# Attention with q normed like k, unnormalised probabilities, and the inverse sums applied to the transposed values

## The chip, the cores and the metric

One core of a Trainium2 chip runs the whole program. The metric is the device time of one execution in microseconds (us), median of several runs. A profile is one more execution, recorded by the hardware.

## The reference

One transformer layer in fp32 on x of 4 x 1024 x 512: attention, then a mixture of experts with 64 experts (top 8 of 4 of 8 expert groups) and a shared MLP. The change touches attention alone:

```python
q = _rmsnorm((x @ wq).reshape(b, s, H, DK), q_norm_w).transpose(0, 2, 1, 3)   # H = 16, DK = 128
latent = x @ w_kv_down                                                        # 128 wide
v = (latent @ wv).reshape(b, s, H, DK).transpose(0, 2, 1, 3)
k = concatenate([rope(latent @ w_k_rope), latent @ w_k_nope])                 # 64 + 64 per head
q = concatenate([rope(q[..., :64]), q[..., 64:]])
k = _rmsnorm(k, k_norm_w)
scores = where(causal, einsum('bhqd,bhkd->bhqk', q, k) / sqrt(DK), min)
out = einsum('bhqk,bhkd->bhqd', softmax(scores), v) @ wo
x = x + out
```

with `_rmsnorm(x, w) = x * rsqrt(mean(x*x) + 1e-6) * w`, x normalised by a layer norm before it, and s = 1024 positions.

## The kernel before

A block prepares the weights (it multiplies wv and wo per head, and splits fp32 weights into a high and a low part). Then a loop runs over the 4 batches: `attend`, and `route`, which routes tokens and computes the shared MLP. After it, `experts` runs the 64 experts. An fp32 product is made of three fp32r matmuls (`mm3`, lines 89 to 94: high x high, high x low, low x high), so every operand of a product is stored as a high part (a copy by ScalarE) and a low part (a subtraction by VectorE).

`attend` keeps the residual `acc` (8 tiles of 128 rows x 512) in SBUF and works through 8 groups of two heads (`PAIR`). A group has 16 steps, n = 8h + t for head h and query tile t. All engines run an unrolled `body` of the 16 steps, in the order written; semaphores order them against each other. In step n:

- TensorE: `score` for step n+2 into psS (two buffers); at odd n `values` for a pair u of query tiles (latent^T x probabilities, 128 x 256, result already transposed); `rows` (t = 0 to 7 in steps 0 to 7: output rows of the group before); `project` (q and k of the next group, tiles 0 to 7 in steps 6 to 13); `turn` (four transposes that turn q and k of one head and two tiles, at even steps, `TURN_AT`); `turn_probs(n)` (t+1 transposes of probs into psT).
- VectorE: `row_max(n+2)` (reduction on PSUM, negated) and the product `bias` of it with the inverse norm of q (line 656); `low_values` (line 667), `add_rows` (681), `sum_squares`, `low_turned` (641, 643), `low_probs(n)` (676), `invert(n+2)` (661), and in steps 9 and 13 `rms` (first estimate of the inverse norms, with the integer shift of line 627), in steps 10 and 14 `rotate` (rope).
- ScalarE: `high_values` (548), `copy_proj` (square and copy, 520 and 523), `high_turned` (531, 532), `high_probs(n)` (561), `exp(n+2)` (541).
- GpSimd: `norm_p(n+2)` (490: probabilities times the inverse of their sum), newton steps for the inverse norms (462), `norm_k` (470), and scattering of some token slots (482).

q is not normed: its inverse norm is the scale of the exponential,

```python
nc.scalar.activation(probs[n % 4][:, 0:(t + 1) * P], psS[:, n % 2, 0:(t + 1) * P], ACT.Exp,
                     bias=bias[:, n % 4:n % 4 + 1], scale=rn[:, t, n // TILES:n // TILES + 1], ...)
```

`values`, `rows`, `project` and `turn` take the two banks of psX in turn: `BANK_OF` gives each task of the group a bank alternately in the order above, and `free[k]` is the semaphore value that says that bank k is free (the last engine that reads it is done). `turn_probs(n)` waits for `normed`, and for `pT_low` of the step before, which frees psT. `turn` of tiles 0 and 4 waits for `rope_done` and `k_normed` (lines 780 to 782).

## Time and profile before

| | us |
|---|---|
| median of 3 runs | 3832.36 (3830.39 to 3840.53) |
| profiled execution: own time | 3842.6 |
| profiled execution: span | 3840.8 |
| attention of the first batch, from the load of its weights to the last add_rows | 130.7 to 780 |
| TensorE busy in that stretch | 569.5 |
| VectorE busy in that stretch | 500.7 |
| ScalarE busy in that stretch | 331.0 |
| GpSimd busy in that stretch | 279.9 |
| experts (third part of the program), from about | 3250 to the end |

Attention takes some 649 us of each batch's 760. The own time is what the device reports, the span runs from the first to the last instruction. Idle time in the table's stretch is what is left of 649.3 us.

### The profile page before, as it was taken

The page shows a single profiled execution, that of the slowest core. Times are in us where ns is not written, and L with a number is a line of the kernel's source. Part 1 is how long each engine was busy: PE and PEld are TensorE (multiplying, and loading weights), DVE is VectorE, ACT ScalarE, POOL GpSimd, SP SyncE. Part 2 cuts the span into 40 slices and gives each one's busy share as a digit, 9 for nine tenths or more (in the row PEclk, how much of TensorE's full clock was granted, in tenths as well). Part 3 has the DMA queues.
Part 4 walks back from the last instruction along what each step waited for, and adds up shares of the span by engine and source line. Part 5 has one row for each costly group of instructions (what it writes and reads, how often), then busy time and mean ns, then how long its engine had stood idle before and what let it go on. Part 6 is the DMA issues. An engine that isn't in the chain of part 4 may idle for free. (4 is left out here: it accounts for less than half of the span.)

```text
span 3840.8 us, 66916 instructions
## 1 busy us (share of the span) xinstructions
PE 3203.6 (83%) x20388; PEld 2751.5 (72%) x20388; DVE 2736.9 (71%) x5874; ACT 1703.7 (44%) x3768; POOL 1721.1 (45%) x2236
## 2 busy tenths in 40 slices
PE   3499899876988998769889987698899871999998
PEld 1388788765887887658878876588788760888786
DVE  2477877766777777667777776677777762777775
ACT  2355555513554555135545551355455510555554
POOL 0144444423444444234444442344444426677776
PEclk6699999967999999779999997799999975999999
DMA  8400100021000010210000002100000022999997
GB/s 281 146 26 25 38 25 36 12 75 62 26 29 35 25 36 12 75 62 26 28 35 25 36 12 75 62 26 29 34 25 36 12 75 70 230 243 243 242 244 171
DMA packets 171855, 288.01 MB, mean 75 GB/s; under 512 B 27200, under 2 KB 104896, under 8 KB 161584
## 3 DMA queue, kind: packets, MB, share of 16 engines
q1 hardware_dynamic: 118544, 199.91, 15.0%
q0 software_dynamic: 38400, 67.36, 9.1%
q10 hardware_dynamic: 14752, 18.88, 1.4%
q8 instruction: 69, 1.13, 0.1%
q14 instruction: 90, 0.74, 0.1%
HBM read 212.60 MB, written 73.58 MB: 75 GB/s over the span
## 5 line engine op out<-in xcount | busy, mean ns | idle before, releaser
L490 POOL TENSOR_TENSOR probs<-probs,rinv 128x128 f32<-128x128 f32 (+7 forms) x512 | 586.4, 1145 | 1149.5 <-DVE rinv L661 1149.5
L541 ACT ACTIVATE probs<-psS,bias,rn 128x128 f32<-128x128 f32 (+7 forms) x512 | 432.7, 845 | 194.8 <-DVE bias L656 192.9
L561 ACT ACTIVATE pT<-bank 128x512 fp32r<-128x512 f32 (+3 forms) x768 | 354.0, 502 | 177.0 <-PE bank L815 175.6
L676 DVE TENSOR_TENSOR pT<-bank,pT 128x512 fp32r<-128x512 f32 (+3 forms) x768 | 400.5, 548 | 39.8 <-ACT pT L561 37.6
L92 PE MATMUL bank<-pT,lat 128*128 128x256 f32 (+1 forms) x1280 | 393.0, 307 | 28.6 <-DVE acc L681 22.2
L815 PE MATMUL bank<-ident,probs 128*128 128x128 f32 x2304 | 346.7, 278 | 78.8 <-DVE pT L676 78.8
L649 DVE TENSOR_REDUCE nmax<-psS 128x1 f32<-128x128 f32 (+7 forms) x512 | 383.0, 748 | 2.7 <-PE psS L800 2.7
L93 PE MATMUL bank<-pT,lat 128*128 128x256 f32 (+1 forms) x1280 | 384.0, 300 | 0.0
L94 PE MATMUL bank<-pT,lat 128*128 128x256 f32 (+1 forms) x1280 | 382.7, 299 | 0.0
L92 PE MATMUL bank<-wqk,xnT 128*128 128x256 f32 x1024 | 304.0, 297 | 57.4 <-DVE attnT L667 42.5
L815 PEld LDWEIGHTS bank<-ident,probs 128*128 128x128 f32 x2304 | 268.1, 142 | 112.2 <-DVE pT L676 99.3
L520 ACT ACTIVATE sq<-bank 128x512 f32<-128x512 f32 x256 | 153.2, 598 | 378.9 <-PE bank L94 369.8
L92 PE MATMUL psS<-kT,qT 128*128 128x512 f32 (+3 forms) x768 | 307.5, 400 | 11.9 <-DVE kT L643 10.8
L656 DVE TENSOR_TENSOR bias<-nmax,rn 128x1 f32<-128x1 f32 x512 | 280.1, 547 | 20.5
L92 PEld LDWEIGHTS bank<-pT,lat 128*128 128x128 f32 x1280 | 270.1, 211 | 33.7 <-DVE acc L681 26.4
L94 PE MATMUL bank<-wqk,xnT 128*128 128x256 f32 x1024 | 289.9, 283 | 0.0
L93 PE MATMUL bank<-wqk,xnT 128*128 128x256 f32 x1024 | 289.3, 282 | 0.0
L605 DVE TENSOR_REDUCE ss<-sq 128x4 f32<-128x512 f32 x256 | 174.7, 682 | 157.1 <-ACT sq L520 157.1
L94 PE MATMUL psS<-kT,qT 128*128 128x512 f32 (+3 forms) x768 | 269.9, 351 | 0.0
L93 PEld LDWEIGHTS bank<-pT,lat 128*128 128x128 f32 x1280 | 269.7, 211 | 0.0
L94 PEld LDWEIGHTS bank<-pT,lat 128*128 128x128 f32 x1280 | 269.0, 210 | 0.0
L93 PE MATMUL psS<-kT,qT 128*128 128x512 f32 (+3 forms) x768 | 268.7, 350 | 0.0
(264 smaller groups left out, 9277.2 us busy)
## 6 DMA issues: line engine op xcount, KB each, us to landing
wqk<-wqk_split SPq DMA_DIRECT2D x32, 1280.0 KB, 5.4
wvo<-wvo_split SPq DMA_DIRECT2D x32, 1024.0 KB, 4.8
gu_raw<-in_w_gate SPq DMA_DIRECT2D x64, 352.0 KB, 4.5
gu_raw<-in_w_up SPq DMA_DIRECT2D x64, 352.0 KB, 5.8
dn_raw<-in_w_down SPq DMA_DIRECT2D x64, 256.0 KB, 3.6
wqk_split<-part ACTq DMA_DIRECT2D x10, 1024.0 KB, 7.8
acc<-in_x SPq DMA_DIRECT2D x10, 1024.0 KB, 8.1
wvo_split<-vo ACTq DMA_DIRECT2D x16, 512.0 KB, 7.7
```

Source lines behind the costliest of these rows:

```text
L92: nc.tensor.matmul(dst, lh, rh, start=start, stop=False)
L93: nc.tensor.matmul(dst, lh, rl, start=False, stop=False)
L94: return nc.tensor.matmul(dst, ll, rh, start=False, stop=stop)
L490: nc.gpsimd.tensor_tensor(p, p, rinv[:, n % 4:n % 4 + 1].to_broadcast([P, (t + 1) * P]), ALU.mult).then_inc(S["normed"], 1)
L520: nc.scalar.activation(sq[:].rearrange("p s n -> p (s n)"), bank[:], ACT.Square).then_inc(S["squared"], 1)
L541: nc.scalar.activation(probs[n % 4][:, 0:(t + 1) * P], psS[:, n % 2, 0:(t + 1) * P], ACT.Exp, bias=bias[:, n % 4:n % 4 + 1], scale=rn[:, t ...
L561: nc.scalar.activation(pT[u % 2][:, 0, 4 * c:4 * c + k, (n % 2) * P:(n % 2 + 1) * P], psT[c][:, 0:k * P].rearrange("p (j q) -> p j q", q=P ...
L605: nc.vector.tensor_reduce(ss[:, t, :], sq[:], AX.X, ALU.add).then_inc(S["sq_summed"], 1)
L649: nc.vector.tensor_reduce(nmax[:, n % 4:n % 4 + 1], psS[:, n % 2, 0:(t + 1) * P], AX.X, ALU.max, negate=True).then_inc(S["max_made"], 1)
L656: nc.vector.tensor_tensor(bias[:, n % 4:n % 4 + 1], nmax[:, n % 4:n % 4 + 1], rn[:, t, n // TILES:n // TILES + 1], ALU.mult).then_inc(S["b ...
L676: nc.vector.tensor_tensor(pT[u % 2][:, 1][at], psT[c][:, 0:k * P].rearrange("p (j q) -> p j q", q=P), pT[u % 2][:, 0][at].bitcast(F32), AL ...
L815: last = nc.tensor.transpose(psT[c][:, (j - 4 * c) * P:(j - 4 * c + 1) * P], probs[n % 4][:, j * P:(j + 1) * P], ident[:])
```

## The change

q is normed as k is. `norm_qk` multiplies all of a tile's q and k by the inverse norms, in four operations per half with a semaphore step each, and `turn` waits for its two tiles. The exponential then has the scale 1 and the bias nmax, `bias` is gone. The probabilities stay unnormalised, `norm_p` is gone and `turn_probs` waits for the exponential. The inverses (of two steps at once) are spread on TensorE: two transposes of a broadcast column of `rinv` put them as rows into the free half of the values' bank; ScalarE copies them to `scaled`, VectorE multiplies the values into `scaled`, ScalarE takes the high part from there one step later, and GpSimd the low part. Projections come one step earlier. The rope tables are stored once for the two heads.

```diff
-            rope = sb(layers, "rope", [P, 4, TILES, 2 * PAIR, ROT])
+            rope = sb(layers, "rope", [P, 4, TILES, 2, ROT])
...
-            for slot in range(2 * PAIR):
-                if slot < PAIR:
-                    nc.vector.tensor_tensor(rope[:, table, :, slot, :], trig[:, which], w, ALU.mult)
-                else:
-                    nc.vector.tensor_copy(rope[:, table, :, slot, :], trig[:, which])
+            nc.vector.tensor_tensor(rope[:, table, :, 0, :], trig[:, which], w, ALU.mult)
+            nc.vector.tensor_copy(rope[:, table, :, 1, :], trig[:, which])
...
-    bias = sb(st, "bias", [P, 4])
-    rsum = sb(st, "rsum", [P, 4])
-    rinv = sb(st, "rinv", [P, 4])
+    rsum = sb(st, "rsum", [P, 8])
+    rinv = sb(st, "rinv", [P, 8])
+    scaled = [sb(st, f"scaled{i}", [P, 2 * P]) for i in range(2)]
...
-    PROJ_AT = {6 + t: [t] for t in range(TILES)}
+    PROJ_AT = {5 + t: [t] for t in range(TILES)}
...
# GpSimd
-        def norm_k(G, half):
+        def norm_qk(G, half):
             newton_steps(G, half)
             pool.wait_ge(S["rope_done"], 4 * G + 2 * half + 2)
             pool.wait_ge(S["rn_made"], 2 * G + half + 1)
-            k = qk[:, 4 * half:4 * half + 4, PAIR:2 * PAIR, :]
-            r = rn[:, 4 * half:4 * half + 4, PAIR:2 * PAIR].unsqueeze(3).to_broadcast([P, 4, PAIR, DK])
-            nc.gpsimd.tensor_tensor(k, k, r, ALU.mult).then_inc(S["k_normed"], 1)
+            for t in range(4 * half, 4 * half + 4):
+                r = rn[:, t, :].unsqueeze(2).to_broadcast([P, 2 * PAIR, DK])
+                nc.gpsimd.tensor_tensor(qk[:, t], qk[:, t], r, ALU.mult).then_inc(S["qk_normed"], 1)
+
+        def low_values(G, u):
+            h, pair = u // PAIRS, u % PAIRS
+            at = slice(2 * pair * P, (2 * pair + 2) * P)
+            pool.wait_ge(S["attn_high"], 2 * PAIRS * G + u + 1)
+            nc.gpsimd.tensor_tensor(attnT[:, 1, h, at], scaled[u % 2][:], attnT[:, 0, h, at].bitcast(F32),
+                                    ALU.subtract).then_inc(S["attn_low"], 1)
...
-                if n + 2 < STEPS:
-                    norm_p(G, n + 2)
-                elif not last:
-                    norm_p(G + 1, n + 2 - STEPS)
+                if n % 2 == 0 and not (first and n < 4):
+                    low_values(G, n // 2 - 2) if n >= 4 else low_values(G - 1, 2 * PAIRS - 2 + n // 2)
...
# ScalarE
-            act.wait_ge(S["bias_made"], STEPS * G + n + 1)
+            act.wait_ge(S["max_made"], STEPS * G + n + 1)
...
-                                 bias=bias[:, n % 4:n % 4 + 1], scale=rn[:, t, n // TILES:n // TILES + 1],
-                                 accum_out=rsum[:, n % 4:n % 4 + 1]).then_inc(S["exped"], 1)
+                                 bias=nmax[:, n % 4:n % 4 + 1], scale=1.0,
+                                 accum_out=rsum[:, n % 8:n % 8 + 1]).then_inc(S["exped"], 1)
+
+        def spread_rinv(G, u, opening=False):
+            act.wait_ge(S["valued"], 2 * PAIRS * G + u + 1)
+            if not (opening and u < 2):
+                act.wait_ge(S["attn_low"], 2 * PAIRS * G + u - 1)
+            nc.scalar.activation(scaled[u % 2][:], psX[BANK_OF["values", u]][:, 2 * P:4 * P], ACT.Copy).then_inc(S["rinv_spread"], 1)
...
-            act.wait_ge(S["valued"], 2 * PAIRS * G + u + 1)
-            nc.scalar.activation(attnT[:, 0, h, 2 * pair * P:(2 * pair + 2) * P], psX[BANK_OF["values", u]][:, 0:2 * P],
+            act.wait_ge(S["attn_scaled"], 2 * PAIRS * G + u + 1)
+            nc.scalar.activation(attnT[:, 0, h, 2 * pair * P:(2 * pair + 2) * P], scaled[u % 2][:],
...
                 if n % 2 and not (first and n == 1):
-                    high_values(G, n // 2 - 1) if n > 1 else high_values(G - 1, 2 * PAIRS - 1)
+                    spread_rinv(G, n // 2 - 1, first) if n > 1 else spread_rinv(G - 1, 2 * PAIRS - 1)
+                if n % 2 == 0 and not (first and n < 4):
+                    high_values(G, n // 2 - 2) if n >= 4 else high_values(G - 1, 2 * PAIRS - 2 + n // 2)
...
# VectorE
-            nc.vector.tensor_tensor(bias[:, n % 4:n % 4 + 1], nmax[:, n % 4:n % 4 + 1],
-                                    rn[:, t, n // TILES:n // TILES + 1], ALU.mult).then_inc(S["bias_made"], 1)
...
         def invert(G, n):
+
             dve.wait_ge(S["exped"], STEPS * G + n + 1)
-            nc.vector.reciprocal(rinv[:, n % 4:n % 4 + 1], rsum[:, n % 4:n % 4 + 1]).then_inc(S["rinv_made"], 1)
...
+            nc.vector.reciprocal(rinv[:, n % 8 - 1:n % 8 + 1], rsum[:, n % 8 - 1:n % 8 + 1]).then_inc(S["rinv_made"], 1)
+
+        def scale_values(G, u):
+            dve.wait_ge(S["rinv_spread"], 2 * PAIRS * G + u + 1)
+            nc.vector.tensor_tensor(scaled[u % 2][:], psX[BANK_OF["values", u]][:, 0:2 * P], scaled[u % 2][:],
+                                    ALU.mult).then_inc(S["attn_scaled"], 1)
...
# TensorE
-            if pair in (0, 2):
-                pe.wait_ge(S["rope_done"], 4 * G + 2 * (pair // 2) + 2)
-                pe.wait_ge(S["k_normed"], 2 * G + pair // 2 + 1)
+            if h == 0:
+                pe.wait_ge(S["qk_normed"], TILES * G + 2 * pair + 2)
...
-            pe.wait_ge(S["normed"], STEPS * G + n + 1)
+            pe.wait_ge(S["exped"], STEPS * G + n + 1)
...
             pe.wait_ge(S["pT_low"], NCH * G + CHUNK[2 * u + 2])
+            pe.wait_ge(S["rinv_made"], 2 * PAIRS * G + u + 1)
             pe.wait_ge(*free)
+            for i in range(2):
+                nc.tensor.transpose(psX[BANK_OF["values", u]][:, (2 + i) * P:(3 + i) * P],
+                                    rinv[:, (2 * u + i) % 8:(2 * u + i) % 8 + 1].to_broadcast([P, P]), ident[:])
...
-                    free[k] = (S["attn_low"], 2 * PAIRS * of + u + 1)
+                    free[k] = (S["attn_scaled"], 2 * PAIRS * of + u + 1)
...
-        turn(G0, 0, 1, (S["qk_copied"], TILES * G0 + TILES))
+        turn(G0, 0, 1, (S["qkT_low"], 2 * PAIRS * G0 + 1))
```

## Rows read from the trace of the kernel before

**Rows 1.** The page's first part: busy us, share of the span, instructions.
```profile
PE 3203.6 (83%) x20388; PEld 2751.5 (72%) x20388; DVE 2736.9 (71%) x5874; ACT 1703.7 (44%) x3768; POOL 1721.1 (45%) x2236
```

**Rows 2.** Busy time by stretch, two middle groups of batch one; clock, DMA share, GB/s.
```profile
465.76:541.50 75.74, 67.89 (x483) 60.71 (x482) 60.54 (x130) 40.15 (x97) 34.93 (x52) 1.00 0.09 31
541.50:618.75 77.25, 69.41 (x483) 62.24 (x482) 60.54 (x130) 40.13 (x97) 34.93 (x52) 0.98 0.09 31
```

**Rows 3.** Waits of TensorE, whole run: who, for whom, us, times, longest.
```profile
PE bank L785 <- DVE attnT L667: 50.2, 28, 1.9
PE bank L92 <- DVE attnT L667: 42.5, 32, 1.9
PE bank L785 <- DVE acc L681: 38.5, 28, 2.9
...
PE bank L92 <- DVE acc L681: 22.2, 27, 0.9
...
PE bank L92 <- DVE kT L643: 12.5, 28, 0.5
```

**Rows 4.** Timeline, steps 14 to 0: start, us, engine, line, operation [idle before].
```profile
467.98 0.99 PE L815 MATMUL bank<-ident,probs 128*128 128x128 f32 x7 [0.94 <-DVE pT L676]
...
473.00 1.12 PE L815 MATMUL bank<-ident,probs 128*128 128x128 f32 x8 [1.47 <-DVE pT L676]
...
475.27 0.44 DVE L617 TENSOR_TENSOR qk<-qk,prod 128x256 f32<-128x256 f32 x1
...
475.79 1.90 POOL L470 TENSOR_TENSOR qk<-qk,rn 128x1024 f32<-128x1024 f32 x1 [0.35 <-DVE qk L617]
...
476.08 1.62 DVE L656 TENSOR_TENSOR bias<-nmax,rn 128x1 f32<-128x1 f32 x1
477.63 0.41 DVE L667 TENSOR_TENSOR attnT<-bank,attnT 128x256 fp32r<-128x256 f32 x1
...
478.09 0.33 PE L785 MATMUL bank<-ident,qk 128*128 128x128 f32 x1 [1.75 <-DVE attnT L667]
```

**Rows 5.** The page's costliest groups: busy us, mean ns, idle before and releaser.
```profile
L490 POOL TENSOR_TENSOR probs<-probs,rinv 128x128 f32<-128x128 f32 (+7 forms) x512 | 586.4, 1145 | 1149.5 <-DVE rinv L661 1149.5
...
L815 PE MATMUL bank<-ident,probs 128*128 128x128 f32 x2304 | 346.7, 278 | 78.8 <-DVE pT L676 78.8
...
L656 DVE TENSOR_TENSOR bias<-nmax,rn 128x1 f32<-128x1 f32 x512 | 280.1, 547 | 20.5
```

**Rows 6.** Single lines of the code: duration in ns, min/median/max, first and last start.
```profile
L490 POOL TENSOR_TENSOR probs<-probs,rinv x512: 390/1150/1896, 184.0 to 3067.1; 128x128 f32<-128x128 f32 x22, 128x512 f32<-128x512 f32 x22, 128x896 f32<-128x896 f32 x22, 128x256 f32<-128x256 f32 x21
...
L661 DVE RECIPROCAL rinv<-rsum x512: 143/162/166, 183.8 to 3066.9; 128x1 f32<-128x1 f32 x171
...
L627 DVE TENSOR_SCALAR newt<-newt x64: 174/1007/1877, 169.0 to 3003.0; 128x16 int32<-128x16 int32 x64
...
L667 DVE TENSOR_TENSOR attnT<-bank,attnT x256: 407/411/425, 192.8 to 3075.5; 128x256 fp32r<-128x256 f32 x128
...
L676 DVE TENSOR_TENSOR pT<-bank,pT x768: 273/610/693, 186.6 to 3071.3; 128x512 fp32r<-128x512 f32 x128, 128x128 fp32r<-128x128 f32 x64
...
L548 ACT ACTIVATE attnT<-bank x256: 372/384/424, 191.4 to 3075.1; 128x256 fp32r<-128x256 f32 x128
...
L815 PE MATMUL bank<-ident,probs x2304: 270/273/474, 184.8 to 3070.2; 128*128 128x128 f32 x192
```

**Rows 7.** Timeline of TensorE, step 6: seven transposes and the matmul behind them.
```profile
506.24 0.93 PE L815 MATMUL bank<-ident,probs 128*128 128x128 f32 x7
506.92 0.36 PE L92 MATMUL psS<-kT,qT 128*128 128x256 f32 x1
```

**Rows 8.** Timeline of TensorE, opening and first group of batch two.
```profile
935.94 0.47 PE L92 MATMUL psS<-kT,qT 128*128 128x128 f32 x1 [2.70 <-DVE kT L643]
...
961.33 0.38 PE L92 MATMUL bank<-wqk,xnT 128*128 128x256 f32 x1 [1.88 <-DVE attnT L667]
```

**Rows 9.** Busy time by stretch, four microseconds behind step 0 of a group.
```profile
557.50:561.50 4.00, 4.00 (x24) 3.91 (x24) 0.81 (x3) 0.39 (x1) 0.74 (x1) 0.70 0.01 0
```

More of the change, by code:

```diff
@@ L484, in scatter_late @@
                 bounds_check=SLOTS - 1, oob_is_err=False).then_inc(S["late_scattered"], 16)
-        def norm_p(G, n):
-            t = n % TILES
-            p = probs[n % 4][:, 0:(t + 1) * P]
-            pool.wait_ge(S["rinv_made"], STEPS * G + n + 1)
-            nc.gpsimd.tensor_tensor(p, p, rinv[:, n % 4:n % 4 + 1].to_broadcast([P, (t + 1) * P]), ALU.mult).then_inc(S["normed"], 1)
         def body(g, G, first, last):
             for n in range(STEPS):
-                if n + 2 < STEPS:
-                    norm_p(G, n + 2)
-                elif not last:
-                    norm_p(G + 1, n + 2 - STEPS)
+                if n % 2 == 0 and not (first and n < 4):
+                    low_values(G, n // 2 - 2) if n >= 4 else low_values(G - 1, 2 * PAIRS - 2 + n // 2)
                 if n == 2:
@@ L502, in body @@
                 if n == 9 and not last:
-                    norm_k(G + 1, 0)
+                    norm_qk(G + 1, 0)
                 if n == 13 and not last:
-                    norm_k(G + 1, 1)
-        norm_k(b * GROUPS, 0)
-        norm_k(b * GROUPS, 1)
-        norm_p(b * GROUPS, 0)
-        norm_p(b * GROUPS, 1)
+                    norm_qk(G + 1, 1)
+        norm_qk(b * GROUPS, 0)
+        norm_qk(b * GROUPS, 1)
         groups(pool, body)
+        low_values(b * GROUPS + (GROUPS - 1), 2 * PAIRS - 2)
+        low_values(b * GROUPS + (GROUPS - 1), 2 * PAIRS - 1)
         hold(pool, S["late_scattered"], (b + 1) * (16 * LATE * GROUPS))
@@ L598, in _ @@
         groups(act, body)
+        high_values(G0 + (GROUPS - 1), 2 * PAIRS - 2)
+        spread_rinv(G0 + (GROUPS - 1), 2 * PAIRS - 1)
         high_values(G0 + (GROUPS - 1), 2 * PAIRS - 1)
@@ L609, in rotate @@
             dve.wait_ge(S["qk_copied"], TILES * G + 4 * half + 4)
-            x = qk[:, 4 * half:4 * half + 4].rearrange("p t s n -> p (t s) n")
-            x1, x2 = x[:, :, 0:ROT], x[:, :, HALF:HALF + ROT]
-            tab = [rope[:, i, 4 * half:4 * half + 4].rearrange("p t s n -> p (t s) n") for i in range(4)]
+            x = qk[:, 4 * half:4 * half + 4].rearrange("p t (w s) n -> p (t w) s n", s=PAIR)
+            x1, x2 = x[:, :, :, 0:ROT], x[:, :, :, HALF:HALF + ROT]
+            tab = [rope[:, i, 4 * half:4 * half + 4].rearrange("p t w n -> p (t w) n").unsqueeze(2).to_broadcast([P, 8, PAIR, ROT])
+                   for i in range(4)]
             for dst, src, i in ((prod[:, 0], x2, 1), (prod[:, 1], x1, 3), (x1, x1, 0), (x2, x2, 2)):
@@ L628, in rms @@
             if not opening:
-                dve.wait_ge(S["exped"], STEPS * G - 4 + 4 * half)
-                dve.wait_ge(S["k_normed"], 2 * G - 1 + half)
+                dve.wait_ge(S["qk_normed"], TILES * G - 4 + 4 * half)
             dve.wait_ge(S["ms_halved"], 2 * G + half + 1)
@@ L689, in body @@
                 if n % 2 and not (first and n == 1):
-                    low_values(G, n // 2 - 1) if n > 1 else low_values(G - 1, 2 * PAIRS - 1)
+                    scale_values(G, n // 2 - 1) if n > 1 else scale_values(G - 1, 2 * PAIRS - 1)
                 for t in OUT_AT.get(n, []) if not first else []:
@@ L699, in body @@
                 low_probs(G, n)
-                if n + 2 < STEPS:
+                if n % 2 and n + 2 < STEPS:
                     invert(G, n + 2)
-                elif not last:
+                elif n % 2 and not last:
                     invert(G + 1, n + 2 - STEPS)
@@ L754, in _ @@
         row_max(G0, 1)
-        invert(G0, 0)
         invert(G0, 1)
         groups(dve, body)
-        low_values(G0 + (GROUPS - 1), 2 * PAIRS - 1)
+        scale_values(G0 + (GROUPS - 1), 2 * PAIRS - 1)
         for t in range(TILES):
@@ L844, in body @@
             free[BANK_OF["turn", 0, 1]] = (S["qkT_low"], 2 * PAIRS * G + 2)
-            free[1 - BANK_OF["turn", 0, 1]] = (S["qkT_low"], 2 * PAIRS * G + 1) if first else (S["attn_low"], 2 * PAIRS * G - 1)
+            free[1 - BANK_OF["turn", 0, 1]] = (S["qk_copied"], TILES * G + TILES) if first else (S["attn_scaled"], 2 * PAIRS * G - 1)
             for n in range(STEPS):
@@ L903, in _ @@
         values(G, 2 * PAIRS - 1, free[k])
-        free[k] = (S["attn_low"], 2 * PAIRS * G + 2 * PAIRS)
+        free[k] = (S["attn_scaled"], 2 * PAIRS * G + 2 * PAIRS)
         for t in range(TILES):
```

22 lines of the change are left out of this document (5 added, 17 removed).

## The prediction

> **What bounds the kernel now.** First the page's first part: TensorE is busy 3203.6 us of a 3840.8 us span, more than any other engine [rows 1]. The change touches attention: 4 batches of 8 groups (pairs of heads), 32 groups of 16 steps each. So the second view is the busy time in single groups. A middle group takes 75.74 us, or 77.25; TensorE is busy 67.9 to 69.4 of it, VectorE 60.5, ScalarE 40.1 and GpSimd 34.9 [rows 2]. TensorE sets the pace, and some 7.8 us of a group are its idle time. The third view, the waits by engine, says where that comes from: always VectorE. The six places sum to 244.7 us: 78.8 for probabilities to be copied out of psT before the next step's transposes (line 676) [rows 5], 92.7 for the low part of the values (667), 60.7 for add_rows (681) and 12.5 for the low part of k (643) [rows 3]; 7.6 us for each of 32 groups. TensorE never waits there for GpSimd's norm_p, which runs two steps ahead. So norm_p's own time on the chain is nothing; what counts is what it does to VectorE.
>
> The timeline around one group's step 0 shows that. At 475.79 GpSimd starts a 1.90 us product; VectorE's one-element `bias` starts at 476.08 and takes 1.62 us, to 477.70, just when GpSimd is done (477.69). Only then comes line 667, and behind it TensorE, idle for 1.75 us, turns the next heads [rows 4]. Over the run `bias` costs 280.1 us of VectorE, 547 ns each [rows 5], and the integer shift in rms (line 627) runs from 174 to 1877 ns, with a median of 1007 [rows 6]. The operations that read PSUM don't stretch: line 676 never passes 693 ns, line 667 never 425 [rows 6].
>
> **The change part by part.**
>
> VectorE loses `bias` (280.1/32 = 8.75 us per group), half of 512 reciprocals of 162 ns (1.3 us), and the stretch of line 627 (two a group, 0.83 us each, 1.7 us) [rows 5, 6]. scale_values takes the place of low_values with the same shape, 411 ns for 411 [rows 6]. The rotation keeps its sizes, 0.44 us an operation [rows 4]; its new order of axes I count at nothing, covered by VectorE's slack but for one place below (six operations, so 0.1 us on each would be 0.6 us a group there). VectorE falls from 60.5 to about 48.8 us per group. That is no gain in itself; it makes VectorE punctual.
>
> GpSimd loses norm_p (586.4/32 = 18.3 us) and norm_k (2 x 1.90). It gains eight norms of 512 elements and eight low_values of 256. From 390 ns at 128 elements and 1896 at 1024, these are about 1.04 and 0.61 us [rows 6], so 8.3 + 4.9 us: from 34.9 to 26.0. ScalarE gains eight spreads of 384 ns [rows 6], 3.1 us on 40.1, hidden under TensorE.
>
> TensorE gains two transposes for each pair of query tiles: 16 per group, 512 in all. A row says 278 ns each [rows 5], but that is duration, and they overlap. What counts is the distance between starts: seven take from 506.24 to 506.92, 0.097 us each [rows 7]. A broadcast source isn't in the trace. I take 0.1 us, the distance, as all else in them is alike: 51 us. The bounds are 50, and 0.278 x 512 = 142 if each stood alone.
>
> The idle time, place by place, in a group that follows another:
> - Step 14, transposes of probs (0.94 us before [rows 4]). Project 7 came in step 13, and ScalarE did its square and copy ahead of the copy to pT; it now comes in step 12. The chain is then only ScalarE's and VectorE's copies of the first chunk, 0.6 and 0.69, against two short pieces of TensorE work. 0.5 stays.
> - Step 15, transposes (1.47 us [rows 4]). low_probs was late by line 627, stretched to nearly 1.9. 0.1 stays.
> - Step 0, the turn (1.75 us [rows 4]). Here the change brings a wait of its own. TensorE used to arrive at 478.09 - 1.75 = 476.34. Without 1.47 and 0.4 of step 14's idle time, and with 0.2 for new transposes and as much saved on the restart, it arrives near 474.4. The rotation ended at 475.71; 1.7 us (line 627) and 0.35 (the earlier copies) sooner it ends at 473.65. scale_values follows two operations later, in time. But the turn now needs the norms of two tiles, 2 x 1.04 with 0.1 to start, so 475.8 to 476.4, whichever of the two chains shifts less. Between 1.4 and 2.0 stay, and I take 2.0, because low_values and newton steps stand in the same queue. Queued behind it are all of TensorE's later steps, with ScalarE's high_turned.
> - add_rows before the turn of step 6 and before values in step 1 (38.5 and 22.2 us [rows 3]): both late by a stretched `bias` in front. 0 stays.
> - project in step 12 (42.5 us in 32 [rows 3]): line 667 came behind rotation, a stretched `bias` and rms. 0.3 stays. Line 643, 0.45 us a time: 0.
> - For a wait that I haven't found, 0.5.
>
> So 3.4 us stay in each of 28 groups: 95 of 244.7, and 150 go. At the edges: in each batch's first group there are no rows between, so value 1 and project 0 now use one bank back to back, as do projects 0 and 1 (before, one such wait of 1.88 us [rows 8]); 2.4 us x 4 = 10. At each opening, turn 1 now waits for the low parts of turn 0, a wait that already stands in front of the first score (2.70 us [rows 8]); the turn behind it costs 0.5 us x 4 = 2. The last values of a batch have two more operations, hidden by the rows of tiles 0 to 5. Eight small rope-table operations go: 0.
>
> The clock: after the idle stretch of steps 14 to 0, one group in two has four microseconds with a granted clock of 0.70, between the levels of 1.2 and 2.4 GHz, with TensorE fully busy [rows 9], and is 1.5 us longer (77.25 to 75.74) [rows 2]. The idle cluster shrinks from 4.2 us to 2.6. Of some 16 such stretches I take five gone, 8 us.
>
> A rule that speaks against moving low_values to GpSimd stands beside the row of the 1.62 us that end with GpSimd's product [rows 4]. The Trainium skill (SBUF — State Buffer, SBUF: two separate sides) says that GpSimd and a VectorE operation with two SBUF inputs take one port pair as an exclusive lock; by it the 13.2 us of new GpSimd work a group could stop VectorE, but only in rms and rotation, whose sources both lie in SBUF. The row of line 676, 693 ns at most [rows 6], says the same of the rest, and the sum is the same by both.
>
> Sum: 51 - 150 + 10 + 2 - 8 = -95 us. The profiled execution took 3842.6 us by its own time; -95 makes it 3748. It lies 10.2 above the median of 3832.4, 0.3%, so for the median I forecast 3737.
>
> **The rivals.**
> - *More idle time goes*: GpSimd's norms come in time too, 0.3 us stay in step 0 and 0.2 less elsewhere. 1.9 us less in 28 groups is 53, and with the idle cluster gone ten more us of clock: 3737 - 63 = 3674. For: the two chains of step 0 are both shorter, and I gave them the pessimistic end. Against: rotation and norms follow each other on two engines.
> - *Half the idle time stays*, as ScalarE has one operation more in each step (spread, or high_values, which waits for scale_values) ahead of the copies that TensorE needs, and line order holds them: 51 - 122 + 12 = -59, so 3773. For: the waits are short ones. Against: ScalarE is idle half of a group [rows 2].
> - *The clock falls in every group*: 16 more slow stretches of 1.5 us in place of five fewer, 3737 + 8 + 24 = 3769. Against: with 72 transposes of probs and 32 of heads in a group the clock is 1.00 [rows 2]. The Trainium skill speaks for it (TensorE: Matmul & The Clock Gate, Part 4: PE-mode transpose): a transpose doesn't count as busy for the clock gate in the same way.
> - *Broadcast transposes cost their whole 278 ns*: 142 - 150 + 12 - 8 = -4, so 3828, no change. For: they are the first of each value product, between other kinds of matmul. Against: those of heads stand so too, and follow each other.
> - *Slower: they cost even more*. At the longest in the rows, 474 ns [rows 6], it is 243 - 150 + 12 - 8 = +97: 3929. It decides from 0.3 us each (12 + 142 = 154 against 146). For: no row shows a broadcast source, and they wait for VectorE's rinv at the head of each of 256 products. Against: 2304 others have a median of 273 ns [rows 6].
>
> **How the numbers follow.** Forecast 0.52, more goes 0.17, half stays 0.10, clock 0.07, whole transposes 0.06, slower 0.08. The forecast's own range is 3705 to 3765: step 0's wait from 1.4 to 3 us, the unknown wait from 0 to 1. The range 3670 to 3785 takes in the second, third and fourth and leaves out the last two and tails. 0.3%, about 11 us, is what a measurement can tell from no change. Faster 0.86, same 0.05, slower 0.09.
>
> **What would show it.** A middle group takes about 73 us, VectorE busy about 49, GpSimd 26; TensorE busy about 69.5 and idle 3.4. The transposes of rinv start 0.1 us apart. Line 627's median is near 174 ns. The turn of step 0 waits for GpSimd's norm, about 2 us. The wait for line 676 falls from 78.8 to about 20. I am wrong if TensorE is idle over 5 us a group, or under 2; if the turn of step 12 waits for norms too; if the new transposes stand 0.2 us apart or more; if ScalarE's high_values holds up the copies to pT.

## The result, and the profile of the changed kernel

The changed kernel takes 3623.74 us (median of 4 runs, 3620.80 to 3624.43). Beside it on the same chip the kernel before took 3836.45 (3830.39 to 3849.99): a ratio of 0.9448, with 95% from 0.9423 to 0.9473. The prediction of 3737 and its range, 3670 to 3785, are both too slow. The sign and the chain of causes were right; the gain is 213 us where 95 were forecast, and the likeliest rival named (more idle time goes, 3674) is too slow as well. Times and ratios leave out the few executions that fell in a second, slower state of the chip.

The profiled execution took 3624.4 us by its own time, with a span of 3622.6 and a mean granted clock of 0.914 (0.897 before). The page's first part of the changed kernel, to set beside [rows 1]:

```profile
PE 3146.6 (87%) x20900; PEld 2722.9 (75%) x20900; DVE 2386.8 (66%) x5098; ACT 1720.7 (47%) x4024; POOL 1449.5 (40%) x2172
```

TensorE has 512 more instructions and is busy 57 us less. That looks impossible until the clock is read. The busy time by stretch, middle groups of the changed kernel in batches one and two (the columns as in [rows 2]):

```profile
444.24:514.21 69.97, 68.13 (x499) 61.96 (x498) 48.97 (x106) 40.75 (x105) 26.55 (x51) 1.00 0.10 34
...
1086.04:1155.98 69.94, 68.10 (x499) 61.95 (x498) 48.97 (x106) 40.76 (x105) 26.57 (x51) 1.00 0.10 34
```

All twenty middle groups are alike, 69.94 to 69.97 us at a clock of 1.00. This is the same view of the kernel before, in batch two: a middle group, and two pieces of batch two a little later:

```profile
1149.98:1228.36 78.38, 70.56 (x483) 63.33 (x482) 60.53 (x130) 40.14 (x97) 34.93 (x52) 0.96 0.08 30
...
1238.00:1246.00 8.00, 5.38 (x27) 4.23 (x26) 7.02 (x16) 2.33 (x7) 4.74 (x6) 0.78 0.00 0
1246.00:1254.00 8.00, 8.00 (x42) 7.16 (x42) 3.33 (x7) 1.86 (x5) 1.04 (x1) 0.79 0.00 0
```

The groups on which the prediction stands, 75.74 and 77.25 us [rows 2], are from batch one. In batches two to four all fifteen middle groups took 78.13 to 78.51 at a clock of 0.96: the same work, 2.6 us more. So attention took 649.6 us in the first batch alone, and 667.6 to 667.9 in each of the others. In the second of the two pieces TensorE is busy for all of its 8 us and has a mean granted clock of 0.79, between its levels of 1.2 and 2.4 GHz, behind a piece with 2.6 us of idle time in it.

Where TensorE still waits in the changed kernel, over the whole run (who, for whom, us, times, longest), to set beside [rows 3] and the 78.8 us for psT in [rows 5]:

```profile
PE bank L781 <- POOL qk L467: 39.2, 28, 1.4
...
PE bank L811 <- DVE pT L674: 17.2, 36, 1.2
...
PE bank L781 <- DVE kT L649: 15.8, 4, 3.9
...
PE bank L92 <- DVE scaled L665: 7.8, 8, 1.0
...
PE bank L781 <- DVE acc L679: 4.1, 4, 1.0
```

Line 811 is the transposes of probabilities (815 before), line 781 the turn (785 before). All waits for add_rows but four, and all for the low values, are gone; eight short ones for the scaled values (line 665) are new. In each group that follows another two places stay, seen in the timeline (start, us, engine, line, operation, [idle before]):

```profile
446.35 0.39 PE L822 MATMUL bank<-ident,rinv 128*128 128x128 f32 x2
446.49 0.36 PE L92 MATMUL bank<-pT,lat 128*128 128x256 f32 x1
...
449.97 0.98 PE L811 MATMUL bank<-ident,probs 128*128 128x128 f32 x7 [0.40 <-DVE pT L674]
...
455.19 0.43 DVE L624 TENSOR_TENSOR qk<-qk,prod 128x256 f32<-128x256 f32 x1
...
455.85 4.04 POOL L467 TENSOR_TENSOR qk<-qk,rn 128x512 f32<-128x512 f32 x4
455.88 0.41 DVE L665 TENSOR_TENSOR scaled<-bank,scaled 128x256 f32<-128x256 f32 x1
...
458.02 0.65 PE L781 MATMUL bank<-ident,qk 128*128 128x128 f32 x4 [1.40 <-POOL qk L467]
```

The two new transposes start at 446.35 and the value product behind them at 446.49: 0.07 us each. The two places that wait are step 14, by 0.40 us, and step 0, by 1.40, where the turn needs the second of GpSimd's norms.

**The account.** Attention of the four batches took 2653.0 us before and 2432.9 after; that is the whole of the gain (220, against 218.2 on the span). At a clock of 1.00 a middle group went from 75.74 to 69.97, so 5.77 us less: 6.0 by idle time (7.85 to 1.84) against 0.24 more busy time, in spite of 16 more transposes. The rest is the clock. What the groups and stretches of the kernel before took beyond their fastest alike is 3.5 us in batch one, 13.1 in each later batch (five groups of 2.6) and 4.1 at the end of each of those three: 55 us, where the prediction has 8.

Single lines of the changed kernel (ns, min/median/max), to set beside [rows 6]. Line 634 is the integer shift of rms, line 467 a norm, line 473 GpSimd's low_values:

```profile
L634 DVE TENSOR_SCALAR newt<-newt x64: 174/175/894, 169.7 to 2785.7; 128x16 int32<-128x16 int32 x64
...
L822 PE MATMUL bank<-ident,rinv x512: 272/273/324, 192.9 to 2847.1; 128*128 128x128 f32 x171
...
L467 POOL TENSOR_TENSOR qk<-qk,rn x256: 1037/1040/1046, 174.6 to 2793.6; 128x512 f32<-128x512 f32 x128
...
L473 POOL TENSOR_TENSOR attnT<-scaled,attnT x256: 713/738/758, 196.3 to 2851.6; 128x256 fp32r<-128x256 f32 x128
```

### The profile page after: what moved, and what is told of

It is laid out like the page before. It is cut to its first block and busy times, and to the rows that moved or that the text cites. A ratio compares the mean times of both kernels' runs of the same rounds, so it can differ in the third digit from the quotient of the medians.

```text
span 3622.6 us, 67356 instructions
## 1 busy us (share of the span) xinstructions
PE 3146.6 (87%) x20900; PEld 2722.9 (75%) x20900; DVE 2386.8 (66%) x5098; ACT 1720.7 (47%) x4024; POOL 1449.5 (40%) x2172
## 5 line engine op out<-in xcount | busy, mean ns | idle before, releaser
L473 POOL TENSOR_TENSOR attnT<-scaled,attnT 128x256 fp32r<-128x256 f32 x256 | 188.9, 738 | 888.6 <-ACT attnT L550 887.0
L537 ACT ACTIVATE probs<-psS,nmax 128x128 f32<-128x128 f32 (+7 forms) x512 | 388.8, 759 | 26.7 <-DVE nmax L655 26.7
L92 PE MATMUL bank<-pT,lat 128*128 128x256 f32 (+1 forms) x1280 | 367.4, 287 | 0.0
L93 PE MATMUL bank<-pT,lat 128*128 128x256 f32 (+1 forms) x1280 | 360.5, 282 | 0.0
L94 PE MATMUL bank<-pT,lat 128*128 128x256 f32 (+1 forms) x1280 | 359.7, 281 | 0.0
L811 PE MATMUL bank<-ident,probs 128*128 128x128 f32 x2304 | 340.9, 275 | 17.6 <-DVE pT L674 17.2
L459 POOL TENSOR_TENSOR newt<-newt,newton 128x16 f32<-128x16 f32 x256 | 68.7, 268 | 660.3 <-DVE rn L639 645.2
L467 POOL TENSOR_TENSOR qk<-qk,rn 128x512 f32<-128x512 f32 x256 | 258.3, 1040 | 47.0 <-DVE qk L624 41.6
L93 PEld LDWEIGHTS bank<-pT,lat 128*128 128x128 f32 x1280 | 244.8, 191 | 0.0
L92 PEld LDWEIGHTS bank<-pT,lat 128*128 128x128 f32 x1280 | 244.5, 191 | 0.0
```

The costliest lines, as they stand in the source:

```text
L92: nc.tensor.matmul(dst, lh, rh, start=start, stop=False)
L93: nc.tensor.matmul(dst, lh, rl, start=False, stop=False)
L94: return nc.tensor.matmul(dst, ll, rh, start=False, stop=stop)
L467: nc.gpsimd.tensor_tensor(qk[:, t], qk[:, t], r, ALU.mult).then_inc(S["qk_normed"], 1)
L473: nc.gpsimd.tensor_tensor(attnT[:, 1, h, at], scaled[u % 2][:], attnT[:, 0, h, at].bitcast(F32), ALU.subtract).then_inc(S["attn_low"], 1)
L811: last = nc.tensor.transpose(psT[c][:, (j - 4 * c) * P:(j - 4 * c + 1) * P], probs[n % 4][:, j * P:(j + 1) * P], ident[:])
```

## The experiments

Each ratio is against the kernel before on the same chip, with its 95% interval. "Before" and "after" name the kernel that an edit starts from; medians of the kernel before beside them lie between 3833 and 3852 us. What follows the attention of the last batch took from 752 to 792 us in the traces, though no edit is made there; so where a difference is small, the attention of the four batches in the trace is given beside the median.

### The projections alone, and the projections put back

The change moves each projection one step ahead. First that move alone, in the kernel before, with the waits of the openings that go with it:

```diff
-    PROJ_AT = {6 + t: [t] for t in range(TILES)}
+    PROJ_AT = {5 + t: [t] for t in range(TILES)}
```

> The kernel before with projections one step earlier and nothing else. Theory A (VectorE's lateness makes TensorE's idle time, and the clock falls behind it): bias and rms are still stretched by GpSimd's products, only the 0.94 us wait of step 14 falls to about 0.5, and some other wait grows; 3800 to 3840. Rival B (the shift does the work: projects no longer meet the heavy steps 13 to 15): half of the 213 us or more comes from here, 3730 or below.

It took 3878.2 us, 1.0118 [1.0077, 1.0158]: slower, by 40 us on the medians and by 17 in the attention of the traces (2670.1 for 2653.0). The move alone gains nothing. The wait for psT stays about where it was (75.0 us, 78.8 before), that of the turn for add_rows grows from 38.5 to 51.1 and that of the projection for the low values from 42.5 to 49.9. The expectation, a small gain, failed.

Then the changed kernel with the old steps (the same two lines the other way round) and the old waits of the openings:

> The changed kernel with projections back in steps 6 to 13. Theory A: 3630 to 3660, the 0.94 us wait of step 14 back in 28 groups (about 0.5 us each more than now), clock still 1.00 in the groups. Rival B: over 3720.

It took 3624.1 us, 0.9446 [0.9389, 0.9504]: no difference from the change. The wait for psT doubles, 17.2 to 32.9 us, and a middle group takes 70.47 for 69.97 us, but the last groups of each batch give it back. So the move was worth nothing measurable within the change, and the whole gain has another source.

### norm_p and bias, each taken out of the kernel before

Without norm_p (the probabilities stay unnormalised and nothing makes up for it):

```diff
-                if n + 2 < STEPS:
-                    norm_p(G, n + 2)
...
-            pe.wait_ge(S["normed"], STEPS * G + n + 1)
+            pe.wait_ge(S["exped"], STEPS * G + n + 1)
```

> The kernel before without norm_p: the probabilities stay unnormalised and nothing makes up for it, which is the part of the computation left out. bias, norm_k and the projections stay. Theory A: bias shrinks from 547 ns to about 0.2 us except behind norm_k, rms's shift to 0.2 us; TensorE's idle time in a group falls from 7.8 to about 4 us and the clock mostly recovers: 3670 to 3720. Rival C (GpSimd's product is only hidden work two steps ahead, the port pair does not matter for TensorE): 3820 or more.

3697.7 us, 0.9645 [0.9576, 0.9714]. A middle group at full clock, and the bias, of that kernel:

```profile
382.78:455.18 72.40, 67.46 (x483) 60.66 (x482) 54.51 (x130) 40.02 (x97) 16.37 (x36) 1.00 0.09 33
...
L650 DVE TENSOR_TENSOR bias<-nmax,rn 128x1 f32<-128x1 f32 x512 | 154.0, 301 | 20.5
```

VectorE has the same 130 instructions as in [rows 2] and 6 us less time in them; TensorE never waited for norm_p, and 140 us go with it. The bias falls from 547 ns to 301 in the mean. Its median is 159 and its longest 1840, which fits the two norms of 1.90 us that GpSimd still has.

Without bias (the exponential takes nmax unscaled, which changes what is computed; norm_p stays):

```diff
-                                 bias=bias[:, n % 4:n % 4 + 1], scale=rn[:, t, n // TILES:n // TILES + 1],
+                                 bias=nmax[:, n % 4:n % 4 + 1], scale=rn[:, t, n // TILES:n // TILES + 1],
...
-            nc.vector.tensor_tensor(bias[:, n % 4:n % 4 + 1], nmax[:, n % 4:n % 4 + 1],
-                                    rn[:, t, n // TILES:n // TILES + 1], ALU.mult).then_inc(S["bias_made"], 1)
```

> The kernel before without the product bias: the exponential takes the plain negated maximum, which is the part left out. norm_p stays and still stretches rms's shift. Theory A: TensorE's waits for add_rows (38.5 and 22.2 us) go, and those of low_values shrink, as bias behind norm_k was 1.6 us; rms keeps its stretch and the 1.47 us wait stays: 3690 to 3750. Rival C: bias is not on the way, 3800 or more.

3655.1 us, 0.9523 [0.9467, 0.9580], a larger gain than expected; a middle group is down to 71.41 at a clock of 1.00:

```profile
446.64:518.05 71.41, 67.30 (x483) 60.66 (x482) 52.04 (x114) 39.75 (x97) 34.67 (x52) 1.00 0.09 33
```

Without both:

> The kernel before without norm_p and without bias: q's inverse norm still scales the exponential, but not the maximum, and the probabilities stay unnormalised; both are left out. Theory A (the two together are the whole gain, and the path by transposed values costs the transposes, some 1.4 us a group): the group near 69 us with the clock at 1.00, 3590 to 3630. If the gains add up (140 + 183), 3515.

3593.3 us, 0.9378 [0.9328, 0.9429]. A middle group:

```profile
442.72:512.34 69.62, 66.92 (x483) 60.60 (x482) 49.71 (x114) 39.79 (x97) 16.49 (x36) 1.00 0.09 34
```

One edit alone gives 140, the other 183, the two 244 and not 323: the stretched bias needs both, an operation of VectorE that can be stopped and a GpSimd that stops it. This kernel has none of the 512 new transposes; that the change comes within some 30 us of it says how little the replacement costs.

### The same two, put into the changed kernel as dead work

The load on GpSimd (a product of norm_p's widths into a tile that nothing reads) and a one-element VectorE product behind each row maximum, read by nothing:

```diff
+            nc.gpsimd.tensor_tensor(load[:, 0:(t + 1) * P], xnT[:, 1, 0, 0:(t + 1) * P].bitcast(F32),
+                                    newton[:, 0:1].to_broadcast([P, (t + 1) * P]), ALU.mult).then_inc(S["loaded"], 1)
...
+            nc.vector.tensor_tensor(bias[:, n % 4:n % 4 + 1], nmax[:, n % 4:n % 4 + 1], newton[:, 0:1],
+                                    ALU.mult).then_inc(S["bias_made"], 1)
```

Both:

> The changed kernel with an unused one-element VectorE product behind each row maximum and an unused GpSimd product of norm_p's widths behind each exponential (an addition of two, nothing is left out). Theory A: the pair brings the stretch back, the product behind the maximum takes 0.5 us on average and rms's shift 1 us; idle time in a group goes from 1.8 to 4 us or more and the clock falls in some groups: 3700 to 3780. Rival D (schedule and chain lengths of the change carry the gain): below 3660.

The VectorE product alone:

> The changed kernel with the unused one-element VectorE product alone. It costs VectorE 16 times some 0.2 us a group, with no long GpSimd product beside it but the norms. Theory A: 3625 to 3650. If VectorE's amount of work were what counts rather than the lock, the same product would cost nearly what it does with the GpSimd load.

The GpSimd load alone:

> The changed kernel with the unused GpSimd product alone. Of VectorE only rms and rotation (two SBUF sources) can be stopped, 1 to 3 us a group in steps 9 to 14, and GpSimd's norms and low values queue behind the load, so the turn of steps 12 and 0 waits longer. Theory A: 3650 to 3720. If no lock is at work 3625.

| kernel | median us | ratio | middle group, us | attention, four batches, us |
|---|---|---|---|---|
| changed | 3623.7 | 0.9448 | 69.97 | 2432.9 |
| both | 3826.4 | 0.9971 [0.9931, 1.0012] | 75.95 | 2610.6 |
| product alone | 3707.5 | 0.9685 [0.9599, 0.9771] | 72.29 | 2510.2 |
| load alone | 3702.0 | 0.9679 [0.9598, 0.9760] | 72.62 | 2514.7 |

The product by itself, with both and alone (two kernels), and the shift of rms under the load alone:

```profile
L674 DVE TENSOR_TENSOR bias<-nmax,newton 128x1 f32<-128x1 f32 x512 | 307.9, 601 | 17.6
```

```profile
L659 DVE TENSOR_TENSOR bias<-nmax,newton 128x1 f32<-128x1 f32 x512 | 160.9, 314 | 17.6
```

```profile
L649 DVE TENSOR_SCALAR newt<-newt x64: 174/538/2498, 168.3 to 2858.7; 128x16 int32<-128x16 int32 x64
```

Work that nothing reads and nothing waits for by its data gives back 203 of the 213 us on the medians. In the traces it gives back 178 of the 220 us of attention; the trace with both is 40 us longer outside of attention than the changed kernel's, where nothing was added, and that part isn't explained. Alone the parts cost 84 and 78 (77 and 82 in attention), so together 41 more than their sum, or 19 in attention: the operation that is stopped and the engine that stops it.

The product alone was expected to cost next to nothing. Its median is 161 ns, but it still runs to 909, which fits the norms and low values that GpSimd has in the changed kernel, and TensorE waits again for add_rows. With the load alone TensorE waits less for GpSimd's norms (39.2 us in the changed kernel) and more for psT (17.2 there), so the load does its harm through a late VectorE and not by delaying the norms:

```profile
PE bank L826 <- DVE pT L689: 69.5, 64, 1.9
PE bank L796 <- POOL qk L468: 30.4, 25, 1.9
```

This shows the cause of most of the gain. What it doesn't bring back is the low clock: with both, the groups stand at 0.98 or 1.00, and two neighbours take the same time at either:

```profile
310.40:386.34 75.94, 70.20 (x499) 63.55 (x498) 60.46 (x123) 41.41 (x105) 44.54 (x67) 0.98 0.09 31
386.34:462.29 75.95, 69.03 (x499) 62.06 (x498) 60.48 (x123) 41.29 (x105) 44.56 (x67) 1.00 0.09 31
```

So TensorE's rate doesn't set the length of these groups. What does was not traced.

### One line: bias with a scalar operand

The test of how the stop comes about. The product is the same, but rn goes in as an operand of one scalar per partition and not as a second tensor; norm_p and everything else stay as before:

```diff
-            nc.vector.tensor_tensor(bias[:, n % 4:n % 4 + 1], nmax[:, n % 4:n % 4 + 1],
-                                    rn[:, t, n // TILES:n // TILES + 1], ALU.mult).then_inc(S["bias_made"], 1)
+            nc.vector.tensor_scalar(bias[:, n % 4:n % 4 + 1], nmax[:, n % 4:n % 4 + 1],
+                                    rn[:, t, n // TILES:n // TILES + 1], None, ALU.mult).then_inc(S["bias_made"], 1)
```

> The kernel before with the product bias written as an operation on one tensor and a per-partition scalar operand in place of two tensors. The result is the same. If only operations with two SBUF tensors wait for GpSimd's product, bias falls from 547 ns to some 170 on average, and the time to 3700 to 3760; rms's shift has one SBUF tensor and was stretched to 1 us in the kernel before, so the rival is that this form waits too: no change, 3820 to 3850.

3675.0 us, 0.9572 [0.9524, 0.9621]: one line, 163 us. The bias of this kernel, its middle group in batch two, and what still waits:

```profile
L656 DVE TENSOR_SCALAR bias<-nmax,rn x512: 211/214/217, 181.5 to 2892.2; 128x1 f32<-128x1 f32 x171
```

```profile
1146.00:1218.10 72.10, 67.40 (x481) 60.73 (x480) 55.11 (x131) 39.87 (x96) 34.84 (x52) 1.00 0.09 33
```

```profile
PE bank L815 <- DVE pT L676: 74.2, 68, 1.5
...
PE bank L785 <- POOL qk L470: 42.4, 29, 1.6
```

The form costs more when nothing disturbs it, 214 ns for 158, and never more than 217, under a GpSimd as busy as before. The clock is 1.00 in batch two as well. The waits for add_rows have gone but for four, those for the low values are down from 92.7 us to 14.0; that for psT is not, since the shift of rms still runs to 1878 ns.

The Trainium skill (SBUF — State Buffer, SBUF: two separate sides) says that GpSimd and a VectorE operation with two SBUF inputs, or in a two-port mode, take one port pair as an exclusive lock. By that rule the two-tensor bias is stopped, and this one, with one tensor and a scalar, is not as long as it runs in no two-port mode: the traces agree, 158 to 1739 ns for the one and 211 to 217 for the other.

### The idle time that stays, and the clock behind it

The prediction took GpSimd's norm for what ends the wait of step 0, and asked whether the turn of step 12 would wait too. Here the turns of tiles 0 and 4 (steps 12 and 0) wait for the norms of four tiles, where they had waited for those of two:

```diff
-                pe.wait_ge(S["qk_normed"], TILES * G + 2 * pair + 2)
+                pe.wait_ge(S["qk_normed"], TILES * G + 4 * (pair // 2) + 4)
```

> The changed kernel, the turn waits for all four norms of a half instead of its own two. Step 0's wait of 1.4 us grows by 2.1 to 3.5 us, step 12's from 0 to at most 1.5. If the clock falls behind a long idle stretch, the granted clock of a group falls below 1.00 and a group costs 1.5 to 2.7 us more than the added idle time: 3624 + 28 x (2.1 to 3.6) = 3683 to 3725 without the clock, 40 to 75 us more with it.

3765.2 us, 0.9814 [0.9753, 0.9876]: two thirds of the gain gone, by one line. Two middle groups, and the wait:

```profile
1048.55:1123.18 74.63, 69.84 (x496) 63.43 (x496) 49.01 (x106) 40.95 (x105) 26.55 (x51) 0.98 0.09 32
1123.18:1196.27 73.09, 68.30 (x496) 61.92 (x496) 49.02 (x106) 40.93 (x105) 26.58 (x51) 1.00 0.09 33
```

```profile
PE bank L781 <- POOL qk L467: 134.4, 64, 3.4
```

The wait grows by 95 us and the median by 141; attention in the trace, whose execution is the fastest of the five, grows by 126. Some 24 us of the rest is the clock: four middle groups of five took 1.5 us more at 0.98.

Next the other way: rms, rotation and norms one step earlier, for both halves, in the changed kernel (rms in steps 8 and 12):

> The changed kernel with rms, rotation and norm_qk one step earlier (steps 8 and 12 for rms, 9 and 13 for rotation). Since the projections come in steps 5 to 12, the sums are there. Theory A (the turn of step 0 waits 1.4 us for GpSimd's norms, and a stop costs its idle time and some 0.2 us of drain): 28 x 1.4 to 1.7 = 39 to 48 us faster than the changed kernel, 3576 to 3585. Rival E (rms, now behind the copies of step 12's projection, delays the copy to pT as much): 3615 to 3630.

3621.2 us, 0.9437 [0.9396, 0.9478]: no difference. The wait for GpSimd is gone, and these have grown in its place:

```profile
PE bank L811 <- DVE pT L674: 40.6, 64, 1.2
...
PE bank L92 <- DVE kT L649: 17.2, 28, 0.6
```

Rms and rotation now stand in front of the copies of step 13. With the half that the turn of step 0 doesn't need left in its old place (rms of half one in step 12, of half zero in 9):

> The changed kernel with rms, rotation and norms of the second half alone one step earlier (rms 12, rotation 13); the first half stays at 9 and 10. In the run with both halves early the wait for the norms went, but waits for line 649 (0.6 us, behind the first half's rotation) and 674 came. If the first half made the new waits, 28 x 0.6 to 1.4 = 17 to 39 us faster than the changed kernel, 3585 to 3607; if any rotation ahead of step 13's copies costs as much as the norms, 3615 to 3630.

3625.5 us, 0.9418 [0.9382, 0.9454], beside 3851.7 for the kernel before; a middle group takes 69.55. That is too near to the change to tell on another chip, so both ran once more on one chip:

> The changed kernel as it is, as the measure for the next run on the same chip: 0.944 to 0.946 of the kernel before.

> The changed kernel with rms 12 and rotation 13 for the second half, again. If the 10.7 us of attention in the profile are real, 8 to 14 us less than the run of the changed kernel beside it; if not, within 5 us.

The change took 3615.48 (6 runs, 3608.81 to 3619.49), 0.9431 [0.9399, 0.9464], with half one earlier 3605.31 (6 runs, 3603.40 to 3612.72), 0.9409 [0.9376, 0.9442]: 10.2 us less. The two intervals overlap, but both carry the scatter of the kernel before; run beside run, only one of the six with half one earlier is slower than any of the change's six. So it is most likely a small gain; the groups, 69.55 for 69.92, agree with it (0.37 x 28 is 10.4).

Then rms ahead of invert in steps 9 and 13 of the kernel before, beside the scalar bias of the section above:

> The kernel before with bias in the scalar form and rms ahead of the reciprocal instead of behind it in steps 9 and 13, so the shift isn't issued beside norm_p's product, which the reciprocal sets off. Expected: the shift at 175 ns in place of 1007; the wait for the psT banks of steps 14 and 15 down by 1 to 1.5 us a group: 3635 to 3655 against 3675 with the scalar form alone. Rival: TensorE then waits for the norm at step 0 instead and the time stays at 3665 to 3680.

3711.4 us, 0.9633 [0.9567, 0.9699], where a gain over the scalar bias was expected. It is slower than that by 0.6% by the ratios, whose intervals overlap, and by 20 us in the attention of the traces (2502.1 for 2481.8). Its shift of rms is never stopped (174/175/178 ns). The waits and two middle groups:

```profile
PE bank L787 <- POOL qk L470: 85.0, 30, 3.1
PE bank L817 <- DVE pT L676: 33.0, 40, 1.2
```

```profile
1256.52:1327.92 71.40, 66.89 (x483) 60.58 (x482) 52.56 (x130) 39.91 (x97) 34.97 (x52) 1.00 0.09 33
1693.12:1767.15 74.03, 69.51 (x483) 62.93 (x482) 52.56 (x130) 39.91 (x97) 34.96 (x52) 0.95 0.09 33
```

The two waits sum to 118 us, where the scalar bias alone had 117: as much idle time, with a fast group 0.7 us shorter. But it has a piece of 3.1 us a group in place of several of up to 1.6, and groups run at 0.95 in part and take 2.6 us more. In this pair of kernels the same amount of waiting went with a lower clock where more of it stands together. The length of the longest piece alone doesn't settle it: with four norms the piece is 3.4 us and the groups are at 0.98.

### The transposes, and low_values on GpSimd

Each pair's two spreads done twice in the changed kernel (`for i in (0, 1, 0, 1)`), 512 transposes more:

> The changed kernel with the two transposes of rinv made twice in front of each value product. If they cost TensorE their distance of 0.07 us, 512 more are 36 us: 3655 to 3665; if they cost their duration of 0.27 us, 140 us: 3764.

3678.6 us, 0.9583 [0.9542, 0.9623]. A middle group:

```profile
376.50:447.80 71.30, 69.69 (x514) 63.61 (x513) 49.09 (x107) 40.90 (x105) 26.55 (x51) 1.00 0.09 33
```

From 69.97 to 71.30 for 16 of them: 0.083 us each, 43 in all. The medians say 55, across chips. TensorE's busy time grows by more, from 68.13 to 69.69 or 0.098 us each, and its idle time falls. The Trainium skill (TensorE: Matmul & The Clock Gate, Part 4: PE-mode transpose) says that a transpose doesn't count as busy for the clock gate in the same way. In this kernel that cost nothing: with 120 transposes in a group of the change, and 136 here, the clock is 1.00.

And low_values back on VectorE in the changed kernel, as it was before the change:

> The changed kernel with low_values back on VectorE, at even steps, from the two SBUF tensors. VectorE gets 8 x 0.4 us a group on 49 of 70 busy. If only amount counts, it fits into VectorE's slack: 3620 to 3630. If one more two-SBUF operation is stopped by GpSimd's norms or delays the copies at the tight steps 12 to 0, 0.3 to 1 us a group: 3635 to 3660. In neither case faster.

3666.4 us, 0.9548 [0.9503, 0.9594]: slower by 1.0% or 38 us by the ratios, and by 29 in the attention of the traces. VectorE is busy 52.5 us a group and the group takes 70.97. The operation itself is short and VectorE has slack; but it reads `scaled` and attnT, both in SBUF, and now it is stopped at times (mean 557 ns, median 416):

```profile
L656 DVE TENSOR_TENSOR attnT<-scaled,attnT x256: 411/416/1090, 197.3 to 2884.5; 128x256 fp32r<-128x256 f32 x128
```

TensorE waits 17 us for add_rows in place of 4, and 43.2 for the norms in place of 39.2. How much of that comes from the stops and how much from the eight operations' own place in VectorE's queue isn't separated.

## Why the prediction was wrong

The chain of causes held. Bias and the integer shift were what made VectorE late; TensorE never waited for norm_p, and norm_p's hold on VectorE was what it cost; VectorE fell to 49.0 us a group (predicted 48.8), GpSimd to 26.55 (26.0), the shift's median to 175 ns; no wait for low values or add_rows stays in a middle group; step 0 waits for GpSimd's norm. One of the prediction's own signs of being wrong did come: TensorE is idle 1.84 us a group, under its 2. Sizes failed: three terms of the sum to the same side, and the edges a little to the other.

1. **"Of some 16 such stretches I take five gone, 8 us": the clock.** It measured about 55, a miss of 47, and is the largest single one. The step that failed is the reading: two groups of batch one were taken for all 28, which put the whole price of the clock at 24 us (16 stretches of 1.5), 31 too few. One view of the four batches would have shown 0.96 in every middle group of the last three, and 2.6 us on each. And of the 24, a third was taken as gone where all of it went, 16 more. A slow clock that comes with idle pieces is a price on idle time, and it goes when they go; the runs with four norms and with rms ahead show such a price returning. Why batch one, whose groups have the same 7.8 us of idle time, kept a higher clock than the batches behind it stays open.
2. **"So 3.4 us stay in each of 28 groups": idle time.** 1.84 stay, a miss of 1.56 x 28 = 44. Step 14 was right (0.5 predicted, 0.40 measured), step 15 nearly (0.1, 0). Step 0 was put at the upper end of its bounds, 2.0, "because low_values and newton steps stand in the same queue", and measured the lower one, 1.40: the four norms run without a gap for 4.04 us, and low_values (0.74 us, not the 0.61 estimated) stands behind them. The 0.3 for project in step 12 and the 0.5 for "a wait that I haven't found" were nothing.
3. **TensorE busy "about 69.5".** It is 68.13, a miss of 1.37 x 28 = 38, in two parts. The new transposes start 0.07 us apart (timeline) and lengthen a group by 0.083 each (made twice), and not by 0.1: 1.1 to 1.3 a group in place of 1.6. By what doubling them adds to TensorE's busy time, 0.098, the term was right. The larger part, or by that last measure all of it, has no term in the sum: TensorE's busy time without them fell by about one us, from 67.89 to between 66.6 and 67.0, and the kernel with neither norm_p nor bias, with the same 483 instructions a group as before and fewer stops, has 66.92. The prediction counted this once, as 0.2 "saved on the restart" in step 0. Five of seven stops in a group went, so by estimate each carries 0.2 us or a little more that the profile books as busy. What that time is, and whether each stop carries it equally, wasn't tried.
4. **The edges.** Here the miss is small and on the other side. Each opening's turn does wait 3.9 us, as foreseen. Outside the 28 groups the prediction has 7 us of gain: 25 of idle time (244.7 - 28 x 7.85), less 12 for the edges and 6 for the first groups' transposes. Measured are some 3: openings and first groups came out 15 us shorter, and the last stretches gained 12 less than two middle groups would.

47 + 44 + 38 = 129, less 4, against 125 (220 - 95) in attention, 123 on the spans and 118 on the medians: the terms are each good to a few us.

**"The sum is the same by both"** failed too, on low_values. The weighing asked only whether the new GpSimd work would stop VectorE, and there it was right. It did not ask what VectorE would suffer if the operation stayed: its new source lies in SBUF and no longer in PSUM, so it would be among those that can be stopped. Put back, it costs 29 us in attention and 38 by the ratios. The weighing also called the sources of rms two in SBUF; its shift has one tensor, and ran to 1877 ns all the same.

**The rivals.** More idle time goes came nearest: idle time fell to 1.84 us a group, where it has 1.5. But the norms were not in time, as it had them; step 0 still waits 1.40 of its 1.75 us, and the rest came from the places around it. It is 50 us short because its clock terms sum to 18, where 55 came, and because it has TensorE's busy time from the forecast. Half the idle stays: ScalarE's high_values (426 ns, 384 before, from SBUF) and spreads held nothing up that the waits show; the exponential fell from 845 to 759 ns. The clock falls, transposes at 278 ns, slower: the clock is 1.00 and the distance 0.07.

The range failed with the sum. Its faster end was one rival's result, and that rival started from the same reading of the clock: an error that all cases share is in none of the ends.

## What to carry to other kernels

Find out for each short operation of VectorE whether GpSimd can stop it, by its min and max over the run: one form of a one-element product ran from 158 to 1739 ns, another at 211 to 217, and changing only that was worth 163 us, where the whole change brought 213. An engine with slack that is late at a few places costs more than its waits: here some 170 us of idle time went (6.0 x 28), and with the 43 for transposes added back 263 us came of it: 55 by the clock, and the rest, by estimate, from some 0.2 us of busy time that went with each stop. Before a group is multiplied by 28, look at the granted clock in all 28.

## What the runs showed of the hardware that was not expected

- A VectorE `tensor_scalar` on one element with a scalar operand per partition was never stopped by GpSimd (211 to 217 ns in the kernel with the scalar bias), while the integer shift on 16 elements, also with one tensor in SBUF, was (175 to 1878 ns in the same kernel). So one tensor or two isn't all that counts; what sets the two apart wasn't tried.
- Transposes whose source is one column broadcast to 128 start 0.07 us apart and lengthen a group by 0.083 us each, with a duration of 273 ns, like those of full tiles.
- ScalarE's exponential with a scale per partition took 845 ns in the mean, with the constant 1 it took 759, over the same eight widths.
- The amount of idle time alone doesn't say what clock a kernel gets: 117 us in pieces up to 1.6 went with 1.00, 118 in pieces up to 3.1 with groups at 0.95, and 7.8 us a group went with 0.98 to 1.00 in batch one and 0.96 behind it. What decides isn't shown.
